# A two-layer gated cross-attention block: low parts of the last weights to GpSimd, the second attention's row scaling to ScalarE

## The chip, the cores and the metric

The kernel runs on one core of one Trainium2 chip. The metric is the device time of one execution in microseconds (us). Engines: PE (TensorE, matmuls and transposes), DVE (VectorE), ACT (ScalarE), POOL (GpSimd) and SP (SyncE, which issues the loads).

## The reference

Four layers, each added to x (2 sequences of 256 rows, 512 wide) after a layer norm and times the tanh of a gate: a cross-attention (32 heads), a feed-forward layer with quantised weights, a second attention (16 heads, 4 groups of keys and values), and a feed-forward layer that picks one column out of every 32. Only the last two bear on the change:

```python
# L1 attention: keys and values from the context and from x itself
q = (latents @ Wq.T).reshape(b, q_len, H, HD)          # H = 16, HD = 96
k = (hidden @ Wk.T).reshape(b, s_len, KV, HD)          # KV = 4, s_len = 512 + 256
scores = jnp.einsum('bkgqd,bksd->bkgqs', q, k) * scale
attn = jax.nn.softmax(scores.astype(jnp.float32), axis=-1)
out = jnp.einsum('bkgqs,bksd->bkgqd', attn, v)         # then @ Wo.T
# L1 feed-forward: the best of each 32 columns, then two matrices of 512 x 1792
inter = xf @ c1_w.T @ c2_w.T
idx = jnp.argmax(blk, axis=-1) + jnp.arange(0, INTER, SPARSITY)
h = jax.nn.relu(jnp.einsum('bkm,bm->bk', w1[idx], xf)); out = jnp.einsum('bkm,bk->bm', w2t[idx], h)
```

## The kernel before

**High and low parts.** Matmuls take each fp32 operand as two parts: ACT copies it into a rounded format (the high part), and DVE or GpSimd subtracts that from the source (the low part). A product is then three matmuls (`product`, lines 216 to 218). Almost everything that PE reads has passed ACT and then DVE (`lo_part`, line 221) or GpSimd.

**The second attention.** It has four heads (0 to 3, groups of keys and values) of 16 steps; a half head is eight steps, one sequence. One step s handles one tile of 128 query rows against 768 keys. Each engine has its own hand-written order (`attention` in each block), and semaphores join them:

- PE: scores of tile n (three matmuls of 512 and three of 256 columns), six transposes of the probabilities of tile n-2, in steps 2, 6, 10 and 14 the products with the values (18 long matmuls, into PSUM bank 6), in steps 5, 7, 13 and 15 one output row (12 long matmuls), then one projection for the next half head into PSUM bank 7. A projection waits until the low part of the one before is made (`pj_done`).
- DVE: the row maximum of tile n (L1277), the reciprocal of the row sum of tile n-1 (L1294), the multiply of that tile's row by it (L1296), two low parts of the transposed probabilities of tile n-2, the low part of the values' product, the addition to x (L1322), and the projection's low part.
- ACT: the exponential of tile n (L1027, with the row sum), two copies of the transposed probabilities of tile n-2 (L1039), the copy of the values' product (L1049), and the copy of the projection (L1079), then pieces of the next head's weights (L315). In steps 2, 6, 10 and 14 the copies of tile n-2 wait until PE is done with the products, since they overwrite what PE reads there.
- GpSimd: the low parts of the weight pieces (L321). Their loads (SP) use two slots; a load waits for the low part of the piece two before.

The projections in a half head are two for the queries (steps 0 and 1), the keys (steps 3 and 4), the values (step 5) and the values' transposes (steps 6 and 7). After the last half head there is nothing to project.

**Weights of the last layer.** They come in 14 groups of 128x1024 through three slots (`load_group1`); the load of group g waits for the low part of group g-3 (`w_done`, one count for all groups). In the last half head ACT makes the high part of groups 0 to 6 in steps 8 to 14 (`group1_hi`, L1112), and DVE the low part in the same steps (`group1_lo`). In step 8 DVE also clears a tile of 128x1024 (L1411). SP issues the load of group 3 behind the loads of the last four pieces of the output weights. Groups 7 to 13 follow the attention; DVE makes the low parts of 7 to 9 and GpSimd of 10 to 13 (L666), and behind those GpSimd makes the inverse root for the next row's norm (L345).

## Time and profile before

| what | us |
|---|---|
| median of 3 runs | 1341.05 |
| lowest and highest run | 1334.93, 1342.73 |
| span of the profiled execution | 1339.4 |
| PE busy in it | 1162.4 (87%) |
| DVE busy | 891.5 (67%) |
| ACT busy | 567.0 (42%) |
| POOL busy | 362.1 (27%) |

The busy times are means over stages of different kinds: the second attention runs from about 850 to 1203 us of the span, and its last half head from 1148.5 to 1194.6. A timeline's row gives start, length and instruction of one engine (x2: two merged into one row), and in brackets how long the engine stood idle before it and what ended that. The granted clock is a share of the full 2.4 GHz.

### The profile page before, as it was taken

Reading aid. Unit: us, or ns where it says so; the run is one execution under the profiler, and the core shown is the slowest. Engines: PE = TensorE matmul, PEld = TensorE weight load, DVE = VectorE, ACT = ScalarE, POOL = GpSimd, SP = SyncE. Lnnn points to the kernel's source line nnn. Section 1 sums busy time; section 2 is a strip of 40 time slices with the busy share of each in tenths; the row PEclk is TensorE's granted clock in tenths of the full one; section 3 lists DMA queues with packets and bytes.
Section 4 is the critical chain, followed back from the end, with each engine's and each line's share of the span. In section 5 each row is a group of like instructions: output and inputs, shape, how many; then the busy total and the mean of one; then the engine's idle time right before and its main releaser. Section 6 shows DMA issues by size and latency. Waiting matters only on the chain.

```text
span 1339.4 us, 18828 instructions
## 1 busy us (share of the span) xinstructions
PE 1162.4 (87%) x6196; PEld 963.0 (72%) x6196; DVE 891.5 (67%) x1788; ACT 567.0 (42%) x1493; POOL 362.1 (27%) x250
## 2 busy tenths in 40 slices
PE   3778989899898989998778868899999999768998
PEld 2667777787777777786656656778888878556786
DVE  4477777877777778766467783466575666666663
ACT  3354645555454555644232121354454544443100
POOL 3164554726364563611000030011120110003000
PEclk9898989999998989988878988899999999888999
DMA  5021121202021121101131010012010010021000
GB/s 180 1 79 48 50 78 39 70 31 78 31 78 47 47 78 33 53 33 55 49 101 44 0 30 7 10 32 70 24 37 6 23 29 1 22 101 63 1 0 32
DMA packets 27815, 60.08 MB, mean 45 GB/s; under 512 B 3922, under 2 KB 6995, under 8 KB 27764
## 3 DMA queue, kind: packets, MB, share of 16 engines
q1 hardware_dynamic: 27060, 58.88, 13.7%
q8 instruction: 31, 0.51, 0.2%
q10 hardware_dynamic: 704, 0.53, 0.1%
q14 instruction: 20, 0.16, 0.0%
HBM read 51.01 MB, written 8.39 MB: 44 GB/s over the span
## 4 chain that ended last, share of the span: by engine, by line
PE 44%; issue 26%; POOL 15%; DVE 9%; ACT 4%; DMA 1%; POOLq 0%; SPq 0%; ACTq 0%; DVEq 0%
PE psum L216 13%; PE psum L217 12%; PE psum L218 12%; DVE pairs L221 4%; POOL pairs L321 4%; PE psum L703 3%; POOL small L345 3%; POOL plain L451 2%; POOL plain L453 2%; POOL plain L445 2%; ACT pairs L1039 1%; POOL plain L455 1%; POOL pairs L666 1%; PE psum L890 1%; PE psum L844 1%
## 5 line engine op out<-in xcount | busy, mean ns | idle before, releaser
L216 PE MATMUL psum<-pairs 128*128 128x512 f32 (+7 forms) x1584 | 606.1, 383 | 15.6 <-DVE pairs L221 7.1
L217 PE MATMUL psum<-pairs 128*128 128x512 f32 (+7 forms) x1584 | 577.3, 364 | 0.0
L218 PE MATMUL psum<-pairs 128*128 128x512 f32 (+7 forms) x1584 | 576.3, 364 | 0.0
L221 DVE TENSOR_TENSOR pairs<-psum,pairs 128x512 fp32r<-128x512 f32 (+4 forms) x480 | 280.4, 613 | 275.1 <-ACT pairs L1039 191.1
L216 PEld LDWEIGHTS psum<-pairs 128*128 128x128 f32 (+2 forms) x1584 | 303.3, 191 | 69.3 <-issue 14.9
L218 PEld LDWEIGHTS psum<-pairs 128*128 128x128 f32 (+2 forms) x1584 | 301.7, 190 | 49.1
L217 PEld LDWEIGHTS psum<-pairs 128*128 128x128 f32 (+2 forms) x1584 | 304.0, 192 | 39.0
L321 POOL TENSOR_TENSOR pairs<-plain,pairs 128x512 fp32r<-128x512 f32 (+2 forms) x120 | 161.6, 1351 | 427.6 <-ACT pairs L315 427.6
L703 PE MATMUL psum<-ident,plain 128*128 128x128 f32 x896 | 139.8, 285 | 74.2 <-DVE plain L1296 53.7
L345 POOL TENSOR_TENSOR small<-small 128x4 f32<-128x4 f32 (+1 forms) x61 | 61.2, 1004 | 473.6 <-DVE small L1503 252.0
L1027 ACT ACTIVATE plain<-plain,small 128x512 f32<-128x512 f32 x128 | 92.7, 724 | 221.5 <-DVE small L1284 221.5
L703 PEld LDWEIGHTS psum<-ident,plain 128*128 128x128 f32 x896 | 109.0, 145 | 103.5 <-DVE plain L1296 64.0
L1039 ACT ACTIVATE pairs<-psum 128x512 fp32r<-128x512 f32 (+1 forms) x256 | 129.9, 534 | 97.4 <-PE psum L218 92.9
L1296 DVE TENSOR_SCALAR plain<-plain,small 128x512 f32<-128x512 f32 (+1 forms) x192 | 133.1, 693 | 6.8
L1027 ACT ACTIVATE plain<-psum,small 128x768 f32<-128x768 f32 x64 | 57.8, 903 | 101.8 <-DVE small L1277 101.8
L1284 DVE CUSTOM_DVE_ANT_0 plain<-psum,plain 128x512 f32<-128x512 f32 x128 | 87.9, 686 | 1.8 <-issue 1.8
L315 ACT ACTIVATE pairs<-plain 128x512 fp32r<-128x512 f32 (+2 forms) x120 | 72.8, 614 | 16.8 <-DMA plain<-w_qkv 12.9
L1277 DVE TENSOR_REDUCE small<-psum 128x1 f32<-128x768 f32 x64 | 60.6, 947 | 3.9 <-PE psum L218 3.9
L1063 ACT ACTIVATE plain<-psum 128x128 f32<-128x128 f32 x192 | 50.4, 275 | 19.7 <-PE psum L218 19.2
L1322 DVE SCALAR_TENSOR_TENSOR plain<-psum,small,plain 128x512 f32<-128x512 f32 x48 | 35.6, 742 | 10.9 <-PE psum L218 10.9
L890 PE MATMUL psum<-ident,plain 128*128 128x128 f32 x112 | 19.3, 314 | 25.0 <-DVE plain L1485 12.0
L1063 ACT ACTIVATION_READ_ACCUMULATOR plain<-psum 128x1 f32 x192 | 39.6, 206 | 0.0
(101 smaller groups left out, 871.6 us busy)
## 6 DMA issues: line engine op xcount, KB each, us to landing
plain<-w SPq DMA_DIRECT2D x80, 256.0 KB, 2.6
w_scratch<-plain SPq DMA_DIRECT2D x14, 512.0 KB, 2.6
plain<-w_scratch SPq DMA_DIRECT2D x14, 512.0 KB, 3.2
plain<-w_w SPq DMA_DIRECT2D x14, 512.0 KB, 4.2
plain<-w_qkv SPq DMA_DIRECT2D x24, 192.0 KB, 2.3
plain<-ffn_w SPq DMA_DIRECT2D x14, 256.0 KB, 2.8
plain<-w_o SPq DMA_DIRECT2D x16, 192.0 KB, 2.6
plain<-ctxT SPq DMA_DIRECT2D x4, 512.0 KB, 6.5
```

The costliest lines, as they stand in the source:

```text
L216: pe.matmul(o, a[0], b[0], start=first, stop=False)
L217: pe.matmul(o, a[0], b[1], start=False, stop=False)
L218: return pe.matmul(o, a[1], b[0], start=False, stop=last)
L221: return dve.tensor_tensor(pr[1], src, pr[0].bitcast(F32), ALU.subtract)
L321: pool.tensor_tensor(dst[1], (raw, raw1)[layer][0:parts, k % RAW_SLOTS, 0:width], dst[0].bitcast(F32), ALU.subtract).then_inc(A[layer]["ra ...
L345: pool.tensor_tensor(dst, src, minus_half[:, 0:src.shape[1]], ALU.pow).then_inc(done, 1)
L703: last = pe.transpose(psum[:, bank, c * P:c * P + P], probs[:, s % 2, (first + c) * P:(first + c + 1) * P], ident[:, :])
L1027: act.activation(dst[:, s % 2, :], src, ACT.Exp, bias=shift[:, s % 4:s % 4 + 1], scale=scale, accum_out=rowsum[:, s % 4:s % 4 + 1]).then_i ...
L1039: act.activation(pt_p[0][:, first:first + tiles, c:c + P], psum[:, bank, 0:tiles * P].rearrange("p (k n) -> p k n", k=tiles), ACT.Copy)\
L1063: last = act.activation(squares[:, to:to + HD0], psum[:, bank, c:c + HD0], ACT.Square, accum_out=sums[:, first + r:first + r + 1])
L1284: dve.tensor_tensor_reduce(logits[:, s % 2, :], psum[:, s % 2, :], nmask[:, place(s)[2], :], 1.0, BIG, ALU.add, ALU.min, to).then_inc(S["s ...
L1296: dve.tensor_scalar(probs[:, s % 2, :], probs[:, s % 2, :], rowinv[:, col], None, ALU.mult)\
```

## The change

Two pieces of work change engine. In the last half head of the second attention the low parts of weight groups 0 to 6 are made by GpSimd and no longer by DVE, in the same steps; DVE waits for the last of them before it goes on with group 7, since all count on one semaphore. And in the whole second attention (64 tiles) ACT multiplies the probabilities by the reciprocal of their row sum, one step later than the exponential and ahead of the copies of the transposed probabilities; DVE still makes the reciprocal.

```diff
@@ GpSimd
+            def group1_lo(g):
+                pool.wait_ge(F[1]["w_hi"], made(g))
+                (lo, src), (hi, _) = group1(1, g), group1(0, g)
+                pool.tensor_tensor(lo, src, hi.bitcast(F32), ALU.subtract).then_inc(F[1]["w_done"], 1)
...
+                    if layer == 1 and not more and group1_of_step(s) is not None:
+                        group1_lo(group1_of_step(s))
@@ ScalarE
+            def normalise(n, s):
+                S = A[1]
+                act.wait_ge(S["rowinv"], made(n))
+                act.activation(probs1[:, s % 2, :], probs1[:, s % 2, :], ACT.Copy, scale=rowinv[:, s % 4:s % 4 + 1])\
+                   .then_inc(S["probs"], 1)
...
                     if current:
                         exponentials(layer, n, s)
+                    if layer == 1 and ((current and s >= 1) or (prev and s < 1)):
+                        normalise(n - 1, s - 1)
                     if (current and s >= 2) or (prev and s < 2):
                         probs_hi(layer, i, n - 2, s)
@@ VectorE
                 dve.reciprocal(rowinv[:, col], rowsum[:, col]).then_inc(S["rowinv"], 1)
+                if layer == 1:
+                    return
...
-                        if layer == 1 and not more and group1_of_step(s) is not None:
-                            group1_lo(group1_of_step(s))
...
+            dve.wait_ge(S["w_done"], made(GROUPS // 2 - 1))
             for g in range(GROUPS // 2, POOL_FROM):
                 group1_lo(g)
```

On DVE, steps 8 and 9 of the last half head stood as follows (128x3x128: low parts of the probabilities; 128x4x256: the low part of a weight group; `a1_s_ps`: scores are there; `a1_t_hi`, `f1_w_hi`: the high part is made):

```order
L1277 TENSOR_REDUCE small<-psum 128x1 [waits a1_s_ps]
L1294 RECIPROCAL small<-small 128x1 [waits a1_exp]
L1296 TENSOR_SCALAR plain<-plain,small 128x768 [waits a1_rowinv]
L221 TENSOR_TENSOR pairs<-psum,pairs 128x3x128 [waits a1_t_hi] x2
L221 TENSOR_TENSOR pairs<-plain,pairs 128x4x256 [waits f1_w_hi]
L1411 MEMSET pairs 128x1024
L1277 TENSOR_REDUCE small<-psum 128x1 [waits a1_s_ps]
```

In the changed kernel the same place on DVE is:

```order
L1290 TENSOR_REDUCE small<-psum 128x1 [waits a1_s_ps]
L1307 RECIPROCAL small<-small 128x1 [waits a1_exp]
L221 TENSOR_TENSOR pairs<-psum,pairs 128x3x128 [waits a1_t_hi] x2
L1425 MEMSET pairs 128x1024
L1290 TENSOR_REDUCE small<-psum 128x1 [waits a1_s_ps]
```

The multiply and the weights' low part are gone; the maximum of the next step follows the memset.

On ACT, the same two steps before (L1027 the exponential, L1039 the copies of the transposed probabilities, L1112 and L315 the high parts of weights):

```order
L1027 ACTIVATE plain,small<-psum,small 128x768
L1039 ACTIVATE pairs<-psum 128x3x128 x2
L1112 ACTIVATE pairs<-plain 128x4x256
L1027 ACTIVATE plain,small<-psum,small 128x768
L1039 ACTIVATE pairs<-psum 128x3x128 x2
L315 ACTIVATE pairs<-plain 96x512
L1112 ACTIVATE pairs<-plain 128x4x256
```

and in the changed kernel (L1038 is the multiply):

```order
L1032 ACTIVATE plain,small<-psum,small 128x768
L1038 ACTIVATE plain<-plain,small 128x768
L1050 ACTIVATE pairs<-psum 128x3x128 x2
L1125 ACTIVATE pairs<-plain 128x4x256
L1032 ACTIVATE plain,small<-psum,small 128x768
L1038 ACTIVATE plain<-plain,small 128x768
L1050 ACTIVATE pairs<-psum 128x3x128 x2
L315 ACTIVATE pairs<-plain 96x512
L1125 ACTIVATE pairs<-plain 128x4x256
```

A multiply of 768 columns now stands between each exponential and the copies behind it.

On GpSimd, from the last four pieces of the output weights to the end, before (`f1_var_eps`: a row's variance is there):

```order
L321 TENSOR_TENSOR pairs<-plain,pairs 96x512 [waits a1_w_hi] x4
L345 TENSOR_TENSOR small<-small 128x1 [waits f1_var_eps]
L666 TENSOR_TENSOR pairs<-plain,pairs 128x1024 [waits f1_w_hi,f1_w_done]
L666 TENSOR_TENSOR pairs<-plain,pairs 128x1024 [waits f1_w_hi] x3
L345 TENSOR_TENSOR small<-small 128x1 [waits f1_var_eps] x3
```

and in the changed kernel:

```order
L626 TENSOR_TENSOR pairs<-plain,pairs 128x4x256 [waits f1_w_hi]
L321 TENSOR_TENSOR pairs<-plain,pairs 96x512 [waits a1_w_hi]
L626 TENSOR_TENSOR pairs<-plain,pairs 128x4x256 [waits f1_w_hi]
L321 TENSOR_TENSOR pairs<-plain,pairs 96x512 [waits a1_w_hi]
L626 TENSOR_TENSOR pairs<-plain,pairs 128x4x256 [waits f1_w_hi]
L321 TENSOR_TENSOR pairs<-plain,pairs 96x512 [waits a1_w_hi] x2
L626 TENSOR_TENSOR pairs<-plain,pairs 128x4x256 [waits f1_w_hi] x4
L345 TENSOR_TENSOR small<-small 128x1 [waits f1_var_eps]
L626 TENSOR_TENSOR pairs<-plain,pairs 128x1024 [waits f1_w_hi,f1_w_done]
L626 TENSOR_TENSOR pairs<-plain,pairs 128x1024 [waits f1_w_hi] x3
L345 TENSOR_TENSOR small<-small 128x1 [waits f1_var_eps] x3
```

Seven weight groups stand between and behind the four pieces.

## Rows read from the trace of the kernel before

**Rows 1.** windows by stage: length, PE, PEld, DVE, ACT, POOL busy (count), clock, DMA

```profile
1105.50:1148.50 43.00, 42.74 (x260) 35.74 (x259) 26.94 (x52) 18.73 (x42) 0.00 (x0) 1.00 0.00 1
1148.50:1194.60 46.10, 32.69 (x143) 25.44 (x141) 30.64 (x48) 22.21 (x41) 5.06 (x4) 0.74 0.24 77
```

**Rows 2.** groups by shape, whole span: line, engine, names, shapes, count, busy us, mean ns

```profile
L1296 DVE TENSOR_SCALAR plain<-plain,small 128x768 f32<-128x768 f32 x64 | 42.3, 661 | 2.3
L221 DVE TENSOR_TENSOR pairs<-plain,pairs 128x1024 fp32r<-128x1024 f32 x14 | 18.0, 1310 | 4.2 <-ACT pairs L1112 3.8 <-ACT pairs L1018 0.3
L1039 ACT ACTIVATE pairs<-psum 128x384 fp32r<-128x384 f32 x128 | 55.3, 486 | 43.6 <-PE psum L218 41.3 <-PE psum L703 2.3
L1219 ACT ACTIVATE pairs<-plain 16x768 fp32r<-16x768 f32 x1 | 0.8, 828 | 0.0
L1071 ACT ACTIVATE pairs<-psum 128x512 fp32r<-128x512 f32 x32 | 19.5, 611 | 2.4 <-PE psum L772 2.4
L1071 ACT ACTIVATE pairs<-psum,small 128x512 fp32r<-128x512 f32 x16 | 11.1, 692 | 3.6 <-PE psum L772 3.6
L666 POOL TENSOR_TENSOR pairs<-plain,pairs 128x1024 fp32r<-128x1024 f32 x4 | 12.1, 3045 | 22.1 <-ACT pairs L1112 22.1
```

**Rows 3.** timeline, DVE then PE, step 7 to 8 of head 2: start us, us, instructions

```profile
1060.25 1.02 DVE L221 TENSOR_TENSOR pairs<-psum,pairs 128x384 fp32r<-128x384 f32 x2 [0.79 <-ACT pairs L1039]
1061.85 0.45 DVE L221 TENSOR_TENSOR pairs<-psum,pairs 128x288 fp32r<-128x288 f32 x1
...
1062.36 0.36 PE L216 MATMUL psum<-pairs 128*96 128x256 f32 x1
```

**Rows 4.** timeline of ACT, step 8 of head 2, then step 3 of head 3

```profile
1065.46 0.59 ACT L1079 ACTIVATE pairs<-psum 96x512 fp32r<-96x512 f32 x1 [0.43 <-PE psum L218]
...
1123.07 0.86 ACT L1039 ACTIVATE pairs<-psum 128x384 fp32r<-128x384 f32 x2
1124.10 0.59 ACT L1079 ACTIVATE pairs<-psum 96x512 fp32r<-96x512 f32 x1 [0.16 <-PE psum L218]
```

**Rows 5.** timelines of the last half head: DVE; PE; ACT; the chain's load

```profile
1150.90 1.02 DVE L221 TENSOR_TENSOR pairs<-psum,pairs 128x384 fp32r<-128x384 f32 x2 [0.71 <-ACT pairs L1039]
...
1153.61 0.91 DVE L1411 MEMSET pairs<- 128x1024 f32 x1 [0.16 <-issue]
1154.44 0.89 DVE L1277 TENSOR_REDUCE small<-psum 128x1 f32<-128x768 f32 x1
...
1165.85 1.61 DVE L221 TENSOR_TENSOR pairs<-psum,pairs 128x384 fp32r<-128x384 f32 x3 [4.20 <-ACT pairs L1039]
...
1169.57 0.94 DVE L1277 TENSOR_REDUCE small<-psum 128x1 f32<-128x768 f32 x1
...
1191.61 1.61 DVE L221 TENSOR_TENSOR pairs<-psum,pairs 128x384 fp32r<-128x384 f32 x3 [2.89 <-ACT pairs L1039]
...
1194.56 0.95 DVE L1277 TENSOR_REDUCE small<-psum 128x1 f32<-128x768 f32 x1
...
1198.67 0.16 DVE L1294 RECIPROCAL small<-small 128x1 f32<-128x1 f32 x1
...
1199.40 1.02 DVE L221 TENSOR_TENSOR pairs<-psum,pairs 128x384 fp32r<-128x384 f32 x2
...
1157.48 1.51 PE L703 MATMUL psum<-ident,plain 128*128 128x128 f32 x6 [3.81 <-DVE pairs L221]
...
1177.37 0.90 ACT L1027 ACTIVATE plain<-psum,small 128x768 f32<-128x768 f32 x1 [2.93 <-DVE small L1277]
...
1168.94 4.42 DMA plain<-w_w
```

**Rows 6.** timeline of the first attention: DVE, then POOL beside it

```profile
568.86 2.37 DVE L1296 TENSOR_SCALAR plain<-plain,small 128x512 f32<-128x512 f32 x1
...
568.28 2.67 POOL L453 TENSOR_TENSOR plain<-plain 128x1024 f32<-128x1024 f32 x1
```

More of the change, by code:

```diff
@@ L663, in _ @@
             for g in range(POOL_FROM, GROUPS):
-                pool.wait_ge(S["w_hi"], made(g))
-                (lo, src), (hi, _) = group1(1, g), group1(0, g)
-                pool.tensor_tensor(lo, src, hi.bitcast(F32), ALU.subtract).then_inc(S["w_done"], 1)
+                group1_lo(g)
             for t in range(1, TT):
@@ L1289, in normalise @@
                 S = A[layer]
-                probs = probs0 if layer == 0 else probs1
+                probs = probs0
                 col = slice(s % 4, s % 4 + 1)
```

## The prediction

> **What bounds the kernel now.** I read the windows by stage first, since the change touches only the second attention layer. That layer is eight half heads of eight steps. The window 1105.50 to 1148.50 is one of the first seven half heads: in 43.00 us PE is busy 42.74 us at a granted clock of 1.00 [rows 1]. The next window is the eighth, the last half head, which has no projections: 46.10 us, PE busy 32.69 at a mean clock of 0.74, DVE 30.64, ACT 22.21 [rows 1]. So seven half heads run at PE's pace, and in the eighth no engine is full; there the hand-overs from engine to engine set the time.
>
> Then the groups by shape, for the prices [rows 2], and the timelines of single engines, for the slack. In a step ACT runs the exponential of tile n, copies the transposed probabilities of tile n-2 out of PSUM, and copies out the projection that PE has just finished. DVE takes each low part behind it. PE may start a projection only when DVE has emptied the one PSUM bank (7) of the projection before. Is that hand-over loose? At the end of a half head (head 2, step 7 to 8) DVE goes without a pause from low parts (1060.25) to the addition to x to the projection's low part (1061.85, 0.45 us, so done at 1062.30), and PE's next projection starts at 1062.36 [rows 3]: 0.06 us for the hand-over and no slack. PE is full, but DVE and ACT are only just in time for it. I take the same for the two other places where a projection follows so closely (after steps 0 and 3), so that there ACT's slack is all there is.
>
> How much later could ACT be? Before it copies out a projection it waited 0.16 us for PE in step 3 and 0.43 us in step 8 [rows 4]. Two copies of 486 ns each take 0.86 us together [rows 2, 4], so neighbours on ACT overlap by 0.11 us, and the slack from start to start is 0.27 and 0.54 us. In step 7 the copy of the transposed probabilities itself leads DVE's unbroken run, so there the slack is zero. Steps 1, 4, 5 and 6 are followed by 12 or 18 long products before the next projection, and step 2 waits for PE in any case; those can take up a microsecond.
>
> **The change, part by part.**
>
> *The multiply.* DVE loses 64 multiplies of 128x768 at 661 ns [rows 2]. In a step DVE then sat idle 0.79 us for ACT's copies [rows 3], so what is removed there lies in idle time and is worth nothing. ACT gets the same 64 multiplies, between the exponential and the copies of the transposed probabilities. No row shows this one. A copy 768 wide from SBUF took 828 ns [rows 2]; a factor from a column raises a 512-wide copy from 611 to 692 ns, so 81 more [rows 2]; the overlap takes off 0.11. I take 0.83 + 0.08 - 0.11 = 0.80 us per step, call it a. The bounds are 0.72 (the factor is free) and 0.91 (no overlap). Its factor is no wait: the reciprocal stands right behind the maximum on DVE, and the exponential, 0.9 us, is longer.
>
> In the seven full half heads the cover is the slack above, and a is longer than each:
> - step 3 to 4: a less 0.27 = 0.53 us, 7 times: 3.7 us;
> - step 7 to the next step 0: all of a = 0.80 us, 6 times with a projection behind it: 4.8 us;
> - step 0 to 1: a less 0.54 (step 8 is the same place in a half head) = 0.26 us, 6 times: 1.6 us.
>
> PE would wait 10.1 us in all (8.6 at a = 0.72, 12.2 at 0.91). The seventh crossing leads into the last half head and is in the sum below.
>
> *The low parts.* In the last half head DVE loses seven low parts of 128x1024, half of its fourteen at 1310 ns [rows 2]. They stood on the chain, each between the low parts of the probabilities and the next maximum, for which exponential, copies, low parts and PE's transposes wait in turn. I walk that chain, with rows 5 for the kernel before, and count each pass through ACT's multiply as a. The maximum of step 8 comes a late and the low parts behind it (1150.90) 2a. From there to the maximum of step 9 (1154.44) were 3.54 us; without the low part it is 1.02 for the low parts of the probabilities, 0.16 to the memset and 0.83 from its start (1153.61) to the maximum, 2.01: 1.53 saved. One more pass, and the next low parts, PE's transposes that wait for them (1157.48), the products behind those and the low parts at 1165.85 come at 3a - 1.53. From 1165.85 to the maximum of step 11 (1169.57) were 3.72; the three low parts there take 1.61, and 1.53 to the next start, so 2.19 are saved. But now a load is late next: the fourth weight group's load began at 1168.94 and took 4.42 us; on SP's queue it stands behind the last piece of the output weights, whose load waits for GpSimd's second of four pieces. That piece hangs on the same products, so the load moves with them; ACT copies the group (0.95 with overlap) before the exponential of step 12, which was at 1177.37 and now is at 1174.33 + 3a - 1.53, that is 3a - 4.57. The copies of that step add a; the output row, the transposes and the products of step 14 follow unchanged, so the low parts of 1191.61 come at 4a - 4.57. To the maximum of step 15 (1194.56) were 2.95, now 1.53: 4a - 5.99. One more multiply, then the last tile: DVE's reciprocal to the low parts took 1199.40 - 1198.67 = 0.73; now ACT's multiply stands there with two hand-overs, 0.72 + a. The half head ends at 6a - 6.00: six multiplies in series are paid for six microseconds saved. At a = 0.80 that is -1.2 us (-1.7 at 0.72, -0.5 at 0.91). All behind it moves along: the loads of groups 7 to 9 need GpSimd's groups 4 to 6, done well before ACT, behind the last output row, comes to them, and the wait added on DVE ahead of group 7 is met by then, so it costs nothing. What queues behind it on DVE is the choice of blocks; without that cover it would cost GpSimd's remaining time.
>
> *GpSimd.* It was idle nearly all of this half head (5.06 us busy [rows 1]), and the steps give it 46.1 / 8 = 5.8 us each for a part of 3.05 us (the mean of its four late ones [rows 2]), so it keeps up. What is queued behind each is a piece of the output weights (four of them) and then SP's next load; in steps 9 to 11 GpSimd is idle again before the next piece arrives.
>
> Two rows show what parallel work can do: a DVE multiply out of SBUF took 2.37 us while GpSimd's 2.67 us subtraction ran [rows 6]. The DVE instructions left in this half head read PSUM, but for the memset, which no row shows beside GpSimd. It starts some 0.14 us before GpSimd's first low part by the walk. Bounds: nothing, or one such wait, 2.4 us on the chain; I take nothing, since it stands ahead. The Trainium skill (SBUF — State Buffer, Who interferes with whom) has the rule: the shared port pair is locked for a whole instruction, and a VectorE instruction with at most one SBUF input outside the two-port modes does not contend. By it the memset is free (1350.0 us); by the row, if the lock takes it, the time is 1352.4. The row on the multiply agrees with the rule's other half.
>
> *The clock.* In the last half head PE's clock was 0.74 after stalls; at 1.00 its 32.69 us would be 24 [rows 1]. Shorter stalls could give back part: 0 to 4 us, half of the 8.5, since only half of this work lies on the chain. I take 0, because by the walk stalls of 2 to 3 us remain.
>
> *Sum.* 10.1 - 1.2 = +8.9 us on the profiled execution's 1339.4 us: 1348.3. The median of the runs shown lies 1.65 us above that span, so the time is 1350.0 us, 0.7% more than before. Ends: 8.6 - 1.7 - 4 = +2.9 (1344.0) and 12.2 - 0.5 + 2.4 = +14.1 (1355.2).
>
> **The rivals.**
> - *The multiply is hidden.* If ACT's idle time covers it everywhere, the seven half heads stay and the last gains up to the 6.0 us: 1335.1 us, faster than before. For it: ACT was busy 22 us of 46 there. Against it: the zero slack at 1062.30 [rows 3]. The sums above, 7 x (a - 0.27) + 6a + 6a - 6.00 with step 0 covered, come to zero at a = 0.42 us; below that the change gains, and the row for 768 columns is twice that.
> - *The memset waits for GpSimd.* 1352.4 us. For it the row of 2.37 us [rows 6]; against it the order of the two starts.
> - *PE's new waits pull the clock down.* In the last half head the low clock costs 8.5 us, and PE stood still there three times for long (once for 3.81 us [rows 5]), so some 2.8 us for each. If every one of the 13 new waits in steps 3 and 7 did the same, it would be 36 us: 1386 us; two of them already pass 1%. Against it: the new waits are 0.5 to 0.8 us, and the clock was 1.00 throughout the half head of rows 1.
>
> **How the numbers follow.** Forecast 0.74, multiply hidden 0.12, memset 0.08, clock 0.06. The likeliest is 1350.0 us, with its own range of 1344.0 to 1355.2. The range to hold 8 in 10 takes in the memset case and partial cover toward the hidden case: 1340 to 1356. Left out are the hidden case at 1335 and the clock case. A measurement of this kernel can tell about 1% (13.4 us) from no change: the bounds are 1327.6 and 1354.5. Faster by over 1% needs the hidden multiply and a clock that stays up, 0.03. Slower by over 1%: the clock case and the top of the forecast's own range, 0.14. Within 1%: 0.83.
>
> **What would show it.** In the changed profile: half heads of about 44.6 us where they were 43.0, with PE waiting for DVE's low parts in front of the projections; ACT's new row of 64 with a mean near 0.91 us (0.80 from start to start); the stretch from the maximum of step 8 to that of step 15 (46.1 us) near 42; a memset of 0.9 us; the exponential of step 12 held by the load of the fourth group; seven GpSimd parts near 3 us. I am wrong if the first seven half heads keep 43.0 us, if the memset reads over 2 us, or if the granted clock in them falls below 0.95.

## The result, and the profile after

The changed kernel takes 1351.86 us (median of 4 runs, 1351.31 to 1352.9); the kernel before took 1338.85 us beside it (4 runs, 1334.93 to 1342.73). The ratio is 1.0097, with a 95% interval of 1.0068 to 1.0126: slower by about 1%. The profiled span is 1349.3 us against 1339.4, so 9.9 us longer, where the sum of the prediction was +8.9.

To see where the 9.9 us are, I cut the span at four starts of DVE instructions: the maximum of head 1's step 0, the maximum of step 8 of the last head (where its last half head begins), the maximum of its step 15, and the layer norm behind it. The first of these stretches is five half heads with projections (the third to the seventh). Windows of the changed kernel; columns as in [rows 1]:

```profile
934.85:1159.98 225.13, 221.36 (x1293) 179.55 (x1294) 107.54 (x217) 132.66 (x270) 22.26 (x20) 1.00 0.07 18
1159.98:1202.22 42.24, 30.35 (x131) 23.67 (x129) 16.57 (x34) 27.76 (x48) 19.17 (x10) 0.76 0.25 84
1202.22:1211.40 9.18, 4.94 (x25) 3.41 (x24) 4.85 (x12) 5.53 (x12) 2.40 (x1) 0.96 0.19 57
```

Before, the same three were 216.22, 46.05 and 7.56 us long; the first two in windows of the kernel before:

```profile
932.29:1148.51 216.22, 214.96 (x1293) 179.23 (x1292) 136.21 (x256) 102.70 (x230) 22.88 (x20) 1.00 0.06 19
1148.51:1194.56 46.05, 32.64 (x143) 25.39 (x141) 30.59 (x48) 22.21 (x41) 5.06 (x4) 0.74 0.24 78
```

The whole account of the spans:

| stretch | before, us | after, us | difference |
|---|---|---|---|
| up to the layer's first maximum | 850.30 | 849.61 | -0.69 |
| first and second half head | 81.99 | 85.24 | +3.25 |
| third to seventh half head | 216.22 | 225.13 | +8.91 |
| last half head, to the layer norm | 53.61 | 51.42 | -2.19 |
| all behind it | 137.28 | 137.90 | +0.62 |

So the seven half heads that PE bounds lose, each 1.8 us where it is steady, and the last one gains a little. The scatter has to be known before these are compared: among profiles whose code is the same in a stretch, the five half heads agree within 0.1 us (216.14 to 216.24 in six of them, 225.11 to 225.14 in four), the first two half heads together differ by up to 3 us, and the last half head by 1.3 us (52.31 to 53.61 in four). The five half heads are therefore the scale on which single steps are read below. The scatter of the first two goes with PE's granted clock: in the first half head alone it lies between 0.90 and 0.99 in six profiles without the multiply on ScalarE (39.96 us at 0.90, 37.62 at 0.95, 36.94 at 0.99). At nearly the same clock the first half head loses 1.6 us too, as a window of it shows in the kernel with the low parts alone and in the one with another memset (both below):

```profile
847.60:887.56 39.96, 36.19 (x209) 30.39 (x209) 22.23 (x43) 18.14 (x41) 4.01 (x4) 0.90 0.07 20
847.48:889.02 41.54, 36.11 (x209) 30.69 (x209) 17.59 (x36) 23.69 (x48) 4.02 (x4) 0.91 0.07 19
```

ACT's new row, among the groups by shape of the changed kernel, and its place in the timeline of ACT at step 7 of head 2:

```profile
L1038 ACT ACTIVATE plain<-plain,small 128x768 f32<-128x768 f32 x64 | 59.2, 925 | 1.4 <-DVE small L1307 1.4
```

```profile
1066.17 0.90 ACT L1032 ACTIVATE plain<-psum,small 128x768 f32<-128x768 f32 x1 [1.83 <-DVE small L1290]
1066.97 0.19 ACT L1032 ACTIVATION_READ_ACCUMULATOR plain<-psum,small 128x1 f32 x1
1067.06 0.93 ACT L1038 ACTIVATE plain<-plain,small 128x768 f32<-128x768 f32 x1
1067.89 0.85 ACT L1050 ACTIVATE pairs<-psum 128x384 fp32r<-128x384 f32 x2
1068.63 0.41 ACT L1090 ACTIVATE pairs<-psum 128x288 fp32r<-128x288 f32 x1
```

The multiply lasts 0.925 us, and from its start to that of the copy behind it are 0.83 us. In the whole layer it waited for its factor once, 1.4 us; it stands in series with the copies of step 7. What follows from that is in the timelines of DVE and PE at the same hand-over, the place of [rows 3]:

```profile
1068.40 1.02 DVE L221 TENSOR_TENSOR pairs<-psum,pairs 128x384 fp32r<-128x384 f32 x2 [2.27 <-ACT pairs L1050]
1069.34 0.74 DVE L1338 SCALAR_TENSOR_TENSOR plain<-psum,small,plain 128x512 f32<-128x512 f32 x1
1070.00 0.44 DVE L221 TENSOR_TENSOR pairs<-psum,pairs 128x288 fp32r<-128x288 f32 x1
...
1070.49 0.36 PE L216 MATMUL psum<-pairs 128*96 128x256 f32 x1 [0.47 <-DVE pairs L221]
```

DVE runs the same unbroken row as before, and PE's projection starts 0.05 us behind its end, but PE now stood still for it. DVE itself waits 2.27 us for ACT, where it waited 0.79 us in [rows 3]: the time that the removed multiply left (0.66 us), and as much again as ACT is late (0.83), have become a wait.

The last half head, in timelines of DVE and GpSimd, the chain of waits, and the timeline of ACT, the places of [rows 5]:

```profile
1164.37 0.91 DVE L1425 MEMSET pairs<- 128x1024 f32 x1 [0.16 <-issue]
...
1164.55 2.36 POOL L626 TENSOR_TENSOR pairs<-plain,pairs 128x1024 fp32r<-128x1024 f32 x1 [70.85 <-ACT pairs L1125]
...
1179.61 4.58 DMA plain<-w_w
...
1184.21 1.06 ACT L1125 ACTIVATE pairs<-plain 128x1024 fp32r<-128x1024 f32 x1 [0.89 <-DMA plain<-w_w]
1185.17 0.88 ACT L1032 ACTIVATE plain<-psum,small 128x768 f32<-128x768 f32 x1
```

The memset takes the 0.91 us that it took before, although GpSimd's first low part starts 0.18 us behind its start; the load of the fourth group ends last ahead of ACT's copy and the exponential of step 12 (1185.17).

### The profile page after: what moved, and what is told of

Its sections match the earlier page's. It is cut to its first block, busy times and chain, and to the rows that moved or that the text cites. A ratio compares the mean times of both kernels' runs of the same rounds, so it can differ in the third digit from the quotient of the medians.

```text
span 1349.3 us, 18829 instructions
## 1 busy us (share of the span) xinstructions
PE 1168.4 (87%) x6196; PEld 961.3 (71%) x6196; DVE 834.5 (62%) x1717; ACT 615.9 (46%) x1557; POOL 377.6 (28%) x257
## 4 chain that ended last, share of the span: by engine, by line
PE 38%; issue 28%; POOL 14%; DVE 11%; ACT 6%; DMA 2%; POOLq 0%; DVEq 0%; ACTq 0%; SPq 0%
PE psum L216 12%; PE psum L218 11%; PE psum L217 11%; DVE pairs L221 5%; POOL pairs L321 4%; POOL small L345 3%; PE psum L708 2%; POOL plain L451 2%; POOL plain L453 2%; POOL plain L445 2%; ACT pairs L1050 2%; ACT plain L1038 1%; DVE small L1290 1%; POOL plain L455 1%; ACT plain L1032 1%
## 5 line engine op out<-in xcount | busy, mean ns | idle before, releaser
L708 PE MATMUL psum<-ident,plain 128*128 128x128 f32 x896 | 141.3, 286 | 74.6 <-DVE plain L1312 53.7
L1312 DVE TENSOR_SCALAR plain<-plain,small 128x512 f32<-128x512 f32 x128 | 90.8, 709 | 4.6
L315 ACT ACTIVATE pairs<-plain 128x512 fp32r<-128x512 f32 (+2 forms) x120 | 72.9, 616 | 16.7 <-DMA plain<-w_qkv 12.9
L1038 ACT ACTIVATE plain<-plain,small 128x768 f32<-128x768 f32 x64 | 59.2, 925 | 1.4 <-DVE small L1307 1.4
L626 POOL TENSOR_TENSOR pairs<-plain,pairs 128x1024 fp32r<-128x1024 f32 x11 | 28.7, 2615 | 104.4 <-ACT pairs L1125 104.4
```

The source lines that it names most:

```text
L708: last = pe.transpose(psum[:, bank, c * P:c * P + P], probs[:, s % 2, (first + c) * P:(first + c + 1) * P], ident[:, :])
L1312: dve.tensor_scalar(probs[:, s % 2, :], probs[:, s % 2, :], rowinv[:, col], None, ALU.mult)\
```

## The experiments

For each I give the five half heads, the last half head (from the maximum of step 8 to the layer norm) and the whole time. In the diffs, `on_act(s, more, current)` says in which steps' code ScalarE multiplies (the rows of the step before); elsewhere VectorE does it as before.

**The low parts alone.** VectorE keeps all multiplies.

```diff
+def on_act(s, more, current):
+    return False
...
-if layer == 1 and ((current and s >= 1) or (prev and s < 1)):
+if layer == 1 and (...) and on_act(s, more, current):
     normalise(n - 1, s - 1)
```

> Only the first half of the change: GpSimd makes the seven low parts, VectorE keeps all multiplies. Two stretches are compared: A, from the first row maximum of the second attention to the maximum of step 8 of its last half head (298.2 us before, 310.4 with the change), and B, from there to the row statistics behind the last tile (53.6 before, 51.4 with the change). My theory (the multiply on ScalarE costs, the low parts off VectorE gain): A stays at 298.2, B falls by the 6.0 us of the walk, less what VectorE's multiplies wait for GpSimd beside them; those waits lie partly in idle time, so B 47.6 to 49.1 and the time 4 to 6 us below before. Rival (the port): every multiply of VectorE beside a GpSimd part waits out up to 2.4 us on the chain; then B stays at 53 or above and the time is that of before or more.

Measured: five half heads 216.24 us, last half head 47.00; time 1337.06 us against 1342.55, ratio 0.9961 (0.9935 to 0.9986). This half of the change makes the kernel faster, by 6.6 us in the last half head. And the price of parallel work shows where VectorE still multiplies. Timelines of DVE and GpSimd in this kernel, four multiplies of 768 columns and the GpSimd part beside the last three:

```profile
1147.95 0.62 DVE L1316 TENSOR_SCALAR plain<-plain,small 128x768 f32<-128x768 f32 x1
...
1155.62 2.97 DVE L1316 TENSOR_SCALAR plain<-plain,small 128x768 f32<-128x768 f32 x1
...
1164.11 2.84 DVE L1316 TENSOR_SCALAR plain<-plain,small 128x768 f32<-128x768 f32 x1
...
1186.74 2.08 DVE L1316 TENSOR_SCALAR plain<-plain,small 128x768 f32<-128x768 f32 x1
...
1155.81 2.37 POOL L630 TENSOR_TENSOR pairs<-plain,pairs 128x1024 fp32r<-128x1024 f32 x1
...
1164.20 2.34 POOL L630 TENSOR_TENSOR pairs<-plain,pairs 128x1024 fp32r<-128x1024 f32 x1
...
1186.00 2.40 POOL L630 TENSOR_TENSOR pairs<-plain,pairs 128x1024 fp32r<-128x1024 f32 x1 [6.96 <-ACT pairs L1129]
```

Alone a multiply takes 0.62 us; beside GpSimd it ends 0.41 or 0.42 us behind the end of GpSimd's part (1158.59 and 1158.18, 1166.95 and 1166.54, 1188.82 and 1188.40), however long that is. Yet of these long multiplies the chain of waits holds only the one at 1186.74: behind the others something else ended later anyway, PE's products behind the one at 1155.62, the load of the fourth group behind the one at 1164.11. The memset took 0.91 us here too, with GpSimd starting 0.2 us behind it.

**The multiply alone.** ScalarE does all multiplies, VectorE keeps the low parts.

```diff
 # GpSimd, last half head
-    group1_lo(group1_of_step(s))
 # VectorE, last half head
+    group1_lo(group1_of_step(s))
```

> Only the other half: ScalarE multiplies all 64 tiles, VectorE keeps the seven low parts. My theory: A as with the whole change, 310.4 us; B rises by five multiplies in series of 0.83 us, from 53.6 to some 57.8; the time some 16 us above before (about 1355). Rival (the low parts on GpSimd are what costs, by the port or by late parts): A stays near 298 and the time is that of before.

Measured: five half heads 225.11 us, the same as with the whole change; last half head 59.40, 5.8 more than before; time 1363.09 us, ratio 1.0137 (1.0092 to 1.0182). So the whole loss of the full half heads is the multiply's. In the last half head it costs 1.6 us more than five multiplies in series (4.15). Of these, 0.5 lie behind the maximum of step 15, where PE made its transposes at half clock (granted clock 0.70 in that window, 1.00 before); 1.1 lie ahead of it. Most of that is a sixth multiply in series, which this expectation left out: with the low parts on VectorE the fourth group's load is not late, so nothing covers the multiply of step 11, and the stretches behind the maxima of steps 8, 9, 11 and 12 are each longer by 0.81 to 0.83 us. The other 0.3 us I did not settle. Behind the layer norm this profile is 6 us longer than before, at a lower granted clock of the last layer; the kernel with ScalarE's multiplies in the last half head alone showed 3 us of the same, the whole change 0.6, so I count it as scatter of the clock.

**The multiply behind the copies.** If the loss is only that copies wait for a multiply that nobody needs yet, the multiply can stand behind them.

```diff
-    normalise(n - 1, s - 1)
     probs_hi(layer, i, n - 2, s)
+    normalise(n - 1, s - 1)
```

> The whole change, but ScalarE multiplies behind the copies of the transposed probabilities and no longer ahead of them. My theory (the multiply costs by where it stands): in step 7 the copies that lead VectorE's run are no longer late, so that term (6 x 0.83) goes; steps 3 and 0 still push the projection's copy, 7 x 0.56 + 6 x 0.29 = 5.7 us; A 303.9 us. B: the multiplies leave the chain of copies, but two of PE's transposes wait some 0.6 us for a row and the last tile pays 0.8: B 49.5 to 51; time some 2 us above before. Rival (ScalarE's load as such, or the clock, makes the first seven half heads slow): A stays at 310 and the time at 1352.

Measured: five half heads 227.43 us, worse than with the change, last half head 48.04; ratio 1.0086 (1.0057 to 1.0116). This was a miss of my theory. The loss between steps 7 and 8 did go (0.00 us instead of 0.83), but new ones came: 0.75 us between steps 6 and 7, 0.47 between 2 and 3, 0.62 still between 3 and 4. The reason stands in the timeline of ACT at step 14 to 15 of head 2 (the place of 6 to 7 in its other half head), and in that of PE behind it:

```profile
1111.15 0.87 ACT L1054 ACTIVATE pairs<-psum 128x384 fp32r<-128x384 f32 x2 [2.83 <-PE psum L218]
1111.91 0.94 ACT L1042 ACTIVATE plain<-plain,small 128x768 f32<-128x768 f32 x1
1112.73 0.59 ACT L1064 ACTIVATE pairs<-psum 96x512 fp32r<-96x512 f32 x1
...
1112.97 0.87 PE L712 MATMUL psum<-ident,plain 128*128 128x128 f32 x6 [0.61 <-ACT plain L1042]
```

In steps 2 and 6 the copies wait for PE's products (2.83 us here). Ahead of them the multiply lies in that wait and is free; behind them it is late for PE's transposes. One order cannot serve all eight steps.

**Multiplies on ScalarE in the last half head only.**

```diff
+    return (not more and s > HALF) or not current
```

> The whole change, but ScalarE multiplies only from step 9 of the last half head on; before that VectorE does. My theory: A as before, 298.2 us; B pays four multiplies in series for the 6.0 us saved, 4 x 0.83 - 6.0 = -2.7, and perhaps another microsecond since PE's clock comes back earlier: B 50 to 51, time 2.5 to 4 us below before. Rival (the multiply is hidden in the last half head, where ScalarE is half idle): B falls by the full 6 us to 47.6.

Measured: five half heads 216.23 us, last half head 50.08; time 1341.19 us, ratio 0.9983 (0.9961 to 1.0005). The stretches are as expected: the loss of the five is gone, and 3.1 us of the low parts' 6.6 are paid for multiplies in series. The whole time came out 1.4 us below the kernel before where 2.5 to 4 were expected, and its interval holds no change.

**One step at a time.** Three kernels are the one before with ScalarE's multiply in the code of certain steps of the first seven half heads: step 3 (and 11), step 7 (and 15), and steps 1, 2, 4, 5, 6 (and 9, 10, 12, 13, 14). The rows that are scaled there are those of the step before, which the expectations name inexactly.

```diff
+    return s % HALF == 3 and current and (more or s < HALF)
+    return s % HALF == 7 and current and (more or s < HALF)
+    return s % HALF in (1, 2, 4, 5, 6) and current and (more or s < HALF)
```

> The kernel before with one difference: in the seven half heads that PE bounds, the rows of step 3 (and of step 11) alone are scaled by ScalarE, after its exponential, instead of by VectorE. Theory (a multiply in series costs where VectorE handed over to ScalarE without slack, less what the removed VectorE work gave): the step's term is a - 0.27, with the multiply's measured 0.83 us 0.56 per half head. The five half heads from the third to the seventh, which took 216.2 us before and 225.1 with the whole change, then take about 219.0 (218.7 to 219.3). Rival (the lateness is that of ScalarE's total work, 0.83 us more in each of eight steps, and appears wherever its queue is full): one step in eight gives an eighth of the whole 8.9, 217.3.

> The kernel before with one difference: in the seven half heads that PE bounds, the rows of step 7 (and of step 15) alone are scaled by ScalarE, at the head of the step that makes the projections. Theory: this is the hand-over where the copies of step 7 and VectorE's differences ended 0.5 to 2.1 us apart from PE's next product and no time was to be had back, so the whole multiply, 0.83 us, is lost once in each half head: the five half heads from the third to the seventh take about 220.4 us (220.0 to 220.8) against 216.2 before. Rival (an eighth of the whole loss per step): 217.3.

> The kernel before with one difference: in the seven half heads that PE bounds, ScalarE scales the rows of steps 1, 2, 4, 5 and 6 (and 9, 10, 12, 13, 14), VectorE those of steps 0, 3 and 7. Theory: five of the eight multiplies lie in waits that ScalarE had for PE; with the losses of 0.28 at the first two steps and what is given back at steps 3 and 6, the five half heads from the third to the seventh take 216.2 to 218.0 us. Rival (an eighth of the whole loss per multiply, five of them): 221.8.

Measured, one run each, as windows of the five half heads, for step 3, step 7 and the five others:

```profile
930.79:1150.41 219.62, 217.74 (x1293) 179.26 (x1292) 132.68 (x251) 106.33 (x235) 23.05 (x20) 1.00 0.06 18
```

```profile
930.83:1151.43 220.60, 216.94 (x1293) 179.67 (x1294) 133.11 (x251) 106.37 (x235) 22.92 (x20) 1.00 0.06 18
```

```profile
931.05:1147.57 216.52, 215.26 (x1293) 179.28 (x1292) 117.79 (x231) 122.22 (x255) 22.28 (x20) 1.00 0.06 19
```

Against 216.22 that is +3.40, +4.38 and +0.30 us: 0.68, 0.88 and 0.06 for each half head. Two of the eight multiplies carry 7.8 of the 8.9 us, and five others next to nothing, so the loss is not ScalarE's total work. The sum of the three is 8.08; the rest, 0.83 us or 0.17 for each half head, is left for the eighth multiply (step 0), which was not run alone, and for what the multiplies do to each other. Step 3 came out 0.3 us above my range. Its waits hardly show as idle time of PE. In the timelines of PE, its weight loads and DVE at step 11 of head 2 of that kernel,

```profile
1082.62 1.01 PE L710 MATMUL psum<-ident,plain 128*128 128x128 f32 x6
1083.67 0.36 PE L216 MATMUL psum<-pairs 128*96 128x256 f32 x1
...
1082.62 0.77 PEld L710 LDWEIGHTS psum<-ident,plain 128*128 128x128 f32 x6 [0.20 <-DVE pairs L221]
1083.67 0.16 PEld L216 LDWEIGHTS psum<-pairs 128*96 128x96 f32 x1 [0.28 <-DVE pairs L221]
...
1082.00 1.62 DVE L221 TENSOR_TENSOR pairs<-psum,pairs 128x384 fp32r<-128x384 f32 x3 [2.28 <-ACT pairs L1052]
```

the six transposes are one row of 1.01 us, and the projection starts 1.05 us behind their start (0.58 before, 1081.77 and 1082.35), 0.05 us behind the end of DVE's row. The weight loads show what PE's rows bridge: the transposes waited 0.20 us for DVE, and the projection 0.28 us. That is also why PE's busy time rose from 214.96 to 221.36 us in the first window of the result, though the number of its instructions is the same.

**Another memset in the middle of GpSimd's part.** The whole change, and 512 more columns.

```diff
 dve.memset(c1_all.bitcast(F32), 0.0).then_inc(F[1]["rank_hi"], 1)
+dve.memset(pairs[:, 40960:41472].bitcast(F32), 0.0)
```

> The whole change with one more memset of VectorE, 512 columns that nothing reads, straight behind the one of 1024 columns in the last half head, so that it starts in the middle of GpSimd's first low part (which ran from 0.2 us behind the first memset's start, for 2.36 us). Theory (VectorE's memset does not wait for GpSimd and does not hold it): about 0.5 us, half of the 0.91 us of the 1024 columns, and GpSimd's part stays at 2.3 to 2.5 us. Rival (the two engines keep each other out): the memset ends only with GpSimd's part, so 1.5 to 1.8 us, or GpSimd's part is longer by the memset.

Measured, in the timelines of DVE and GpSimd:

```profile
1164.53 0.91 DVE L1425 MEMSET pairs<- 128x1024 f32 x1 [0.16 <-issue]
1165.50 0.48 DVE L1426 MEMSET pairs<- 128x512 f32 x1
...
1164.72 2.37 POOL L626 TENSOR_TENSOR pairs<-plain,pairs 128x1024 fp32r<-128x1024 f32 x1 [70.89 <-ACT pairs L1125]
```

0.48 us wholly inside GpSimd's 2.37 us: neither waits for the other. The order of the two starts, which the prediction leaned on, did not matter.

**Later groups.** Is the load of the fourth group all that holds step 12? The groups from the fourth on are made one step later, first in the whole change, then with the low parts alone.

```diff
-return s - HALF if 0 <= s - HALF < GROUPS // 2 else None
+return {8: 0, 9: 1, 10: 2, 12: 3, 13: 4, 14: 5, 15: 6}.get(s)
```

> The whole change, with the weight groups from the fourth on made one step later in the last half head (the groups of steps 11 to 14 in steps 12 to 15), so that ScalarE's copy of the fourth group no longer stands ahead of the exponential of step 12. Theory (the exponential of step 12 is held by the group's load, 4.58 us, which GpSimd's low parts start late): it starts about 2.0 us sooner (1.06 us of copy and 0.9 us of waiting for the load), the half heads before stay as with the change, and the stretch from the maximum of step 8 to the layer norm takes about 49.4 us instead of 51.4 (49.0 to 50.4, less where the later copies come to stand in the way). Rival (the load does not bind, or its wait only moves to the next exponential): 51.4, within 0.5.

> GpSimd makes the low parts, VectorE keeps all multiplies, and the groups from the fourth on are made one step later. Theory: with the low parts alone the stretch from the maximum of step 8 to the layer norm took 47.0 us, of which the exponential of step 12 waited 1.2 to 1.5 us for the load; without that wait 45.5 to 46.0, unless VectorE's multiplies, which lasted up to 2.97 us in that run where GpSimd was at work and ended 0.4 us behind it each time, come onto the path in its place: then 46 to 48. The half heads before stay at 43.3, and the time is 5 to 7 us below the kernel before.

Measured: with the whole change the last half head took 50.92 us, ratio 1.0083 (1.0052 to 1.0113); with the low parts alone 47.97, time 1332.6 us, ratio 0.9951 (0.992 to 0.9983). As a whole the first is inside the rival's range (51.4, within 0.5), though the wait for the load was real: counted from the maximum of step 8, the exponential of step 12 started at 23.02 us instead of 25.19, so 2.17 sooner, and a piece of the output weights' load (3.47 us), which then stood last on the chain, held it by only 0.1 (it started 1.09 us behind the maximum, that of step 11 0.98). The stretch to the maximum of step 15 became 3.0 us shorter (39.21 against 42.24). But the part behind step 15 became 2.5 us longer (11.71 against 9.18). Its timelines of ACT, DVE and GpSimd, with the late groups:

```profile
1186.28 0.88 ACT L1036 ACTIVATE plain<-psum,small 128x768 f32<-128x768 f32 x1
...
1207.28 2.20 DVE L221 TENSOR_TENSOR pairs<-plain,pairs 128x64 fp32r<-128x64 f32 x1
1209.40 0.15 DVE L1311 RECIPROCAL small<-small 128x1 f32<-128x1 f32 x1
...
1207.05 2.34 POOL L630 TENSOR_TENSOR pairs<-plain,pairs 128x1024 fp32r<-128x1024 f32 x1 [1.87 <-ACT pairs L1129]
```

A difference of 64 columns, 0.21 us in the changed kernel, took 2.20 us because the seventh group's part had moved beside it; the last reciprocal, which ScalarE's last multiply needs, stands behind it. So most of the gain was given back to another wait of VectorE for GpSimd.

With the low parts alone the second case of the expectation came true (46 to 48 us, VectorE's multiplies on the path), and the time, 6.4 us below the kernel before, is inside its 5 to 7. All three of these rows from the timeline of DVE stand on the chain of waits there:

```profile
1160.48 2.85 DVE L1316 TENSOR_SCALAR plain<-plain,small 128x768 f32<-128x768 f32 x1
...
1182.54 2.07 DVE L1316 TENSOR_SCALAR plain<-plain,small 128x768 f32<-128x768 f32 x1
...
1186.13 1.55 DVE L221 TENSOR_TENSOR pairs<-plain,pairs 128x64 fp32r<-128x64 f32 x1
```

**One multiply on ScalarE, at the long one of the chain.** Low parts on GpSimd; ScalarE multiplies in step 15 of the last half head only.

```diff
+    return not more and s == TILES - 1 and current
```

> GpSimd makes the low parts, VectorE keeps all multiplies but one: that of the last step of the last half head, where with the low parts alone VectorE's multiply lasted 2.08 us instead of 0.62, until 0.4 us behind GpSimd's part, on the chain of waits; ScalarE does it. Theory: that 1.46 us goes, ScalarE's 0.83 us comes, so 46.4 us from the maximum of step 8 to the layer norm instead of 47.0 (46.0 to 47.0). Rival (the multiply's long time is a reading of the profile, not a wait): 47.8, 0.83 us more.

Measured: time 1336.83 us, ratio 0.9972 (0.9941 to 1.0002); last half head 49.13 us, of which 1.4 us more were already there before step 15, so the part behind it is what counts: 8.91 us against 8.21 with the low parts alone. From the maximum of step 15 to PE's next transposes were 3.91 us instead of 3.75, so ScalarE's 0.83 us cost 0.16 us more than the long multiply of VectorE; the rest is a set of transposes at half clock (1.51 us instead of 0.92). Neither theory's size was right: the long multiply was a wait, but only about 0.8 us of it lay on the path, since the differences behind it, which started at 1188.82, could not have started before ScalarE's first copy (begun at 1187.56, about 0.5 us).

**Multiplies behind the copies, in the last half head only, with late groups.**

> GpSimd makes the low parts; ScalarE multiplies only from step 9 of the last half head on, and behind the copies of its step instead of ahead of them; the groups from the fourth on are made one step later. Theory: the half heads before stay at 43.3 us (as where ScalarE multiplied only there); the stretch from the maximum of step 8 to the layer norm, which took 48.0 us with the multiplies behind the copies and the exponential of step 12 held by the load, takes 46.0 to 47.5. Rival (the multiplies are in series there too, 0.83 us each): 50 us.

Measured: five half heads 216.14 us, last half head 49.93; time 1338.46 us, ratio 0.9984 (0.9958 to 1.001). To the maximum of step 15 it was 39.26 us, but behind it 10.67, with the difference of 64 columns at 2.32 us beside GpSimd again. A miss of my theory, and as a whole the rival's figure; but 10.67 us behind step 15 compare with 7.99 where all multiplies stood behind the copies and the groups were not late, so the reason is the wait just shown rather than multiplies in series.

No version combines both halves to advantage: the fastest are those with the low parts alone, 0.9961 and, with late groups, 0.9951; their intervals overlap.

## Why the prediction was right, point by point

The forecast, 1350.0 us with +8.9 us, stands beside 1351.86 us and +9.9 us between the spans. The medians differ by 13.0 us, and the interval of the ratio begins at about +9.1 us. Of the 3.1 us between medians and spans, 2.2 are that the profiled run of the kernel before (1341.05) was slower than its median of four (1338.85), 0.55 that the profiled run of the changed kernel was faster than its own, and the rest that the times lie 1.65 and 2.01 us above the spans. That the forecast of the time came within 1.9 us is in part luck: it was built on 1341.05, and the same 8.9 us on 1338.85 would have given 1347.8. By the spans, the seven full half heads lost 12.2 us where 10.1 + 0.8 (the crossing) were predicted, and the last one gained 2.2 instead of 2.0: the mechanism held, and the loss was sized 1.3 us too small.

- *The multiply's price.* Taken at 0.80 us from start to start, it was 0.83, its row 0.925 us instead of 0.91. The overlap with the next instruction was 0.10 us, as worked out.
- *Where it is not hidden.* The reading that PE's full half heads had zero slack at the hand-over from step 7 to 8 was right, and carried the sign: predicted 0.80 us there, measured 0.83 at the crossing and 0.88 for each half head in the kernel with step 7 alone. For step 3 to 4, 0.53 was predicted and 0.68 measured; this is the term that was sized too small. Its slack of 0.27 us was read in one place, step 3 of head 3 [rows 4]; at step 11 of head 2 the copies of before lie 0.94 us from start to start (1079.98 and 1080.92), against 0.75 where ACT has no wait (1081.49 and 1082.24 with step 3's multiply), so there the slack is 0.19, and 0.83 - 0.19 = 0.64. For step 0 to 1, 0.26 was predicted, and the maximum of step 1 is 0.27 to 0.36 us late in the changed profile. What the prediction did not have: another 0.20 to 0.29 us from step 1 to 2 and 0.13 to 0.21 from 4 to 5, given back from 2 to 3 and from 5 to 6. All terms together: 1.59 us predicted for a half head, 1.78 measured.
- *The last half head.* From the maximum of step 8 on, five multiplies remain of the six: 5 x 0.80 - 6.00 = -2.0 us, measured -2.19. The walk's first link, multiply less low part and its waits, 0.83 - 1.53 = -0.70 to the maximum of step 9, was measured as -0.71. The predicted balance also holds when taken apart: the low parts alone gave 6.6 us for the predicted 6.00, and putting the multiplies on top of them cost 51.42 - 47.00 = 4.4 us for five times 0.83 = 4.15. This is closer than the scatter of that stretch (1.3 us) allows one to claim, and it fits as a sum and not in its parts: 3.45 us of the 4.4 lie ahead of the maximum of step 15, where three multiplies on the chain make 2.49, and 0.97 behind it, where two make 1.66 and VectorE's long one goes. Of the surplus ahead, 0.69 us lie between the maxima of steps 13 and 14, where nine of PE's matmuls of 512 columns ran 0.43 us apart instead of six, and the others 0.23. Nor is the count of five a property of the multiplies: without the late load they were six, as the kernel with the multiply alone shows.
- *The load.* The exponential of step 12 was held by the fourth group's load, as the walk had it (4.58 us on the chain). Taken away, that exponential came 2.17 us sooner, as much as expected, but the late groups then cost 2.5 us behind step 15.
- *The memset rival* falls: 0.91 us, and 0.48 us in the middle of GpSimd's part. The row of 2.37 us in [rows 6] was real but belongs to another kind of instruction. The prediction's reading that the VectorE instructions left in this half head read PSUM, but for the memset, overlooked a difference of 64 columns whose two inputs lie in SBUF: in the changed kernel no part of GpSimd ran beside it (0.21 us), with late groups one did (2.20 us). The Trainium skill (SBUF — State Buffer, Who interferes with whom) says that multiplies of a tensor by a scalar may use the shared ports and then block against GpSimd, and that a VectorE instruction with two SBUF inputs meets GpSimd's reads; both agree here (2.97 instead of 0.62 us, 2.20 instead of 0.21 us), and so does its word that an instruction with at most one SBUF input, outside the two-port modes, stays clear.
- *The hidden multiply* falls: five of eight are nearly hidden (0.06 us for each half head), but not those in steps 3 and 7.
- *The clock rival* falls for the five half heads: the granted clock stayed at 1.00 with waits of 0.5 to 0.8 us. In the changed profile it was 0.97 and 0.96 in the two before them, 0.95 and 0.97 in the kernel before. For the first half head it is not closed: the clock was 0.91 there in the other four profiles with all multiplies on ScalarE, about 2.3 us more than at 0.97, and 0.90 in one of six without; so few do not show whether the multiply has a part in it. In the last half head it was 0.76 against 0.74, so no gain to speak of, as taken.
- *GpSimd's parts* were expected near 3 us and took 2.35 to 2.40 us in the last half head; nothing depended on it. The 3.05 us of [rows 2] are a mean of four that ran beside VectorE's choice of blocks; the shortest of the four took 2.37.

The coupling of the two halves of the change is thus plain in the runs: moving the multiply to ScalarE takes VectorE's instructions out of the way of GpSimd's low parts. It does so completely (no VectorE multiply is left in that half head), but the waits it avoids cost about 0.8 us on the path of the kernel with the low parts alone, and the multiply on ScalarE costs 4.4 us there and 12 in the half heads before.

## What to carry to other kernels

An engine with much idle time is not free: ask at each hand-over whether its idle time stands ahead of the instruction that somebody waits for. Here ScalarE was half idle, five of eight multiplies a half head vanished in its waits, and the two at hand-overs without slack cost nearly their whole length. When one engine's work is moved beside another's, look at which instructions last longer in that stretch, and then whether the chain of waits holds them: VectorE's multiplies lost 8.4 us (14.0 instead of 5.6 us for nine) and the path lost about 0.8. And run the parts of a two-part change apart: here one part gains what the other spends.

## What the hardware showed that I had not expected

A held multiply ends a fixed 0.41 to 0.42 us behind GpSimd's instruction, less than the 0.62 us that it takes alone. It is not let in between two of them either: those of 1155.62 and 1164.11 are recorded as starting 0.19 and 0.09 us ahead of a weight group's part, but while GpSimd was still at a piece of the output weights, and they lasted through the whole part that followed without a pause. The piece before the part of 1164.20, in the timeline of GpSimd with the low parts alone:

```profile
1162.94 1.29 POOL L321 TENSOR_TENSOR pairs<-plain,pairs 96x512 fp32r<-96x512 f32 x1 [4.77 <-ACT pairs L315]
```

GpSimd's parts were not longer for it (2.34 to 2.40 us). A row of several instructions can hide a wait: the 0.47 us that the projection came later behind its six transposes count as PE's busy time almost whole. And the length of the first two half heads differs by up to 3 us between profiles of the same code, with granted clocks of 0.90 to 0.99 in the first, while the five behind them, at 1.00, repeat within 0.1 us.
